# The last expert stage of a fused six-layer kernel, restaged as one pipeline of sixteen items

**Profiler page.** One profiled execution on the slowest core, in us unless ns is written; L12 is line 12 of the kernel. 1 busy time (PEld: TensorE's weight loads), 2 busy tenths in 40 slices (PEclk: granted clock), 3 DMA queues, 4 the chain that ended last, 5 costly groups with the idle time before them and its releaser, 6 DMA issues. The chain is left out here.

```text
span 1196.5 us, 33285 instructions
## 1 busy us (share of the span) xinstructions
PE 895.1 (75%) x13988; PEld 621.6 (52%) x13988; DVE 609.8 (51%) x2092; ACT 425.0 (36%) x750; POOL 266.9 (22%) x305
## 2 busy tenths in 40 slices
PE   5999677776999999986778785888984886019910
PEld 2555356663777777762445454466663664006610
DVE  3454367765555566533656664566664664400011
ACT  2344244422554454422334333344342332104300
POOL 2113021101011101102321220212112551640055
PEclk9799789996999999996988888899996998559965
DMA  7788511114000000002422320000001000113324
GB/s 247 276 285 314 217 41 46 41 37 141 1 2 1 1 1 2 1 1 83 148 93 82 100 73 20 12 22 14 22 23 54 2 1 0 38 59 100 104 73 85
DMA packets 42210, 85.55 MB, mean 72 GB/s; under 512 B 5448, under 2 KB 22472, under 8 KB 41544
## 3 DMA queue, kind: packets, MB, share of 16 engines
q1 hardware_dynamic: 38352, 75.05, 19.2%
q0 software_dynamic: 3712, 8.40, 2.7%
HBM read 68.22 MB, written 8.39 MB: 64 GB/s over the span
## 5 line engine op out<-in xcount | busy, mean ns | idle before, releaser
L193 POOL TENSOR_SCALAR variance<-moments 128x4 f32<-128x4 f32 x64 | 14.6, 229 | 584.4 <-DVE moments L172 583.7
L1109 PEld LDWEIGHTS bank<-ew,f_hidden 128*128 128x128 f32 x1024 | 124.1, 192 | 29.7 <-issue 29.7
L1109 PE MATMUL bank<-ew,f_hidden 128*128 128x128 f32 x1024 | 124.3, 275 | 0.0
L1167 ACT ACTIVATE f_hidden<-bank,small 128x512 f32<-128x512 f32 x128 | 87.2, 687 | 104.4 <-PE bank L1098 103.8
L1098 PE MATMUL bank<-f_zT,ew 128*128 128x512 f32 x256 | 124.2, 609 | 0.0
L1268 DVE SCALAR_TENSOR_TENSOR X<-bank,f_share,X 128x128 f32<-128x128 f32 x256 | 72.0, 344 | 96.0 <-PE bank L1109 96.0
L318 PE MATMUL bank<-KX,qT 32*32 32x128 f32 x2048 | 72.0, 278 | 1.1 <-issue 1.0
L195 POOL TENSOR_TENSOR rstd<-variance,const 128x4 f32<-128x4 f32 x64 | 66.4, 1038 | 5.4 <-POOL variance L193 0.2
L372 ACT COPY ST<-bank 128x512 f32<-128x512 f32 x64 | 37.3, 583 | 83.3 <-PE bank L363 83.3
L318 PEld LDWEIGHTS bank<-KX,qT 32*32 32x32 f32 x2048 | 57.9, 108 | 12.6 <-issue 9.4
L1098 PEld LDWEIGHTS bank<-f_zT,ew 128*128 128x128 f32 x256 | 44.7, 195 | 33.7 <-issue 32.6
(11 more groups left out here) (216 smaller groups left out, 1758.8 us busy)
## 6 DMA issues: line engine op xcount, KB each, us to landing
keysT<-ctxT_dram SPq DMA_DIRECT2D x64, 514.0 KB, 5.9
c_keysN<-ctxN_dram SPq DMA_DIRECT2D x32, 512.0 KB, 5.1
VX<-V SPq DMA_DIRECT2D x64, 72.0 KB
f_w<-g_w_dram SPq DMA_DIRECT2D x16, 256.0 KB, 3.2
ew<-f_w_dram SPq DMA_DIRECT2D x2, 1024.0 KB, 12.1
QX<-qT SPq DMA_DIRECT2D x32, 64.0 KB, 2.0
rowspace_dram<-zeros SPq DMA_DIRECT2D x1, 2048.0 KB, 9.8
f_places<-rowspace_dram SPq DMA_DIRECT2D x8, 256.0 KB, 3.3
```

The source lines that it names most:

```text
L1109: mm = nc.tensor.matmul(bank[6 + k][:, t * D:(t + 1) * D], hidden[:, e % 4, f, t * P:(t + 1) * P], ew2[:, at:at + D], start=(f == 0), stop ...
L1167: nc.scalar.activation(hidden[:, e % 4, f, :], bank[2 + 2 * (e % 2) + f][:, :], ACT.Gelu, bias=W("f_b1")[:, 2 * e + f:2 * e + f + 1]).then ...
```

**Starting point.**

| what | before |
|---|---|
| median of 3 runs | 1197.7 us |
| the profiled execution | 1198.32 us, its span 1196.5 us |
| last stage, from its first VectorE row | 913.9 us to the end |
| TensorE busy over the span | 895.1 us, 75% |
| VectorE, ScalarE, GpSimd busy | 51%, 36%, 22% |
| 961 to 971 us, one group of the first block | TensorE 8.75, VectorE 6.29, ScalarE 3.48, GpSimd 5.91 us busy, granted clock 1.00 |
| 1031 to 1049 us, in the scatters | TensorE 0.00, VectorE 4.36, GpSimd 14.02 us busy |
| residual sum of a group (128x512) on VectorE | 0.68 us |
| one expert, first to first transpose in the steady part | 1099.22 to 1107.25 us |

**Computes.**

```python
x = x + _L1_ffn_ref(_layernorm(x, axis=-1), ...)

residual = x.reshape(S, M)                      # S 4096, M 128
attn_out = layer_norm(residual, attn_nw, attn_nb)
logits = attn_out @ wg                          # 8 experts, capacity 512
gates = jax.nn.softmax(logits, axis=-1)
idx = jnp.argmax(gates, axis=-1)
mask1 = jax.nn.one_hot(idx, E)
locations = jnp.cumsum(mask1, axis=0) - mask1   # rank of a token in its expert
mask1 = mask1 * (locations < capacity)          # tokens beyond it are dropped
# the kept tokens' rows of attn_out go to their expert's places
h = jax.nn.gelu(dispatched @ inter_w + inter_b, approximate=True)     # 128 -> 512
expert_out = h @ output_w + output_b                                  # 512 -> 128
moe_out = gate * expert_out[expert, place]
rh = jax.nn.gelu(attn_out @ res_inter_w + res_inter_b, approximate=True)
res_mlp_out = rh @ res_output_w + res_output_b
coef = jax.nn.softmax(attn_out @ res_coef, axis=-1)
out = res_mlp_out * coef[:, :1] + moe_out * coef[:, 1:] + residual
```

**Change tried.** All five blocks of `experts_1` become one. For each group, one set of statistics serves both norms: GpSimd raises two variances to the power -1/2, VectorE makes the output of both norms from X in one step, and updates X by a gain and an offset. VectorE chooses the expert, TensorE ranks the group's tokens (with the counts of earlier groups), and GpSimd scatters the group's four tiles, straight from the norm's buffer (now three slots), without the affine part, which ScalarE applies after the transpose of the places. `rowspace` has a region of 4096 rows for each expert, so that dropped tokens land beyond the 512 places read. Dropped tokens fetch from a cleared region of `results`. Residual network and experts are sixteen items of one loop. The results are stored by the queue of SyncE, and all 32 gathers are issued into a buffer of their own each. The clearing of `rowspace`, in an earlier stage, is eight DMAs instead of one, and one more for `results`.

```diff
-                        def layernorms(g):
-                            steps.start(g)
-
-                            layernorm(dve, steps, norm0 + 2 * g, lambda t: x_tile(g, t), lambda t: Z1[:, t, :],
-                                      lambda: dve.wait_ge(x_passed, g), z1_ready)
-                            dve.wait_ge(z1_ready, TPG * g + TPG)
-
-                            def z2_free():
-                                dve.wait_ge(z2T_ready, g)
-                                dve.wait_ge(a_scaled, g)
-
-                            layernorm(dve, steps, norm0 + 2 * g + 1, lambda t: Z1[:, t, :], lambda t: Z2[:, t, :],
-                                      z2_free, z2_ready)
-                            steps.end()
-
...
-                        def send(g, s, i):
-                            wait_alone(pool, sending_copied, g + 1)
-                            wait_alone(pool, sent_copied, g + 1)
-                            for t in range(TPG):
-                                nc.gpsimd.indirect_dma_start(
-                                    rowspace[:, :], bass.IndirectOffsetOnAxis(ap=sent[:, s, t:t + 1], axis=0),
-                                    sending[:, s, t, :], None).then_inc(rows_sent[s], 16)
-
-                        pool.wait_ge(places_cleared, 16)
-                        groups(pool, send)
...
+                        def rank(g):
+
+                            pe.wait_ge(onehot_ready, g + 1)
+                            oh = onehot[:, g % 2, :, :].rearrange("p t e -> p (t e)")
+                            n, at = TPG * E1, 64
+                            mm = nc.tensor.matmul(bank[1][:, at:at + n], C("before"), oh, start=True, stop=False,
+                                                  skip_group_check=True)
+                            for shift in range(1, TPG):
+                                mm = nc.tensor.matmul(bank[1][:, at + shift * E1:at + n], C("ones"), oh[:, 0:n - shift * E1],
+                                                      start=False, stop=True, skip_group_check=True)
+                            if g > 0:
+                                pe.wait_ge(sums_ready, 2 * g)
+                                mm = nc.tensor.matmul(bank[1][:, at:at + n], C("ones"),
+                                                      sums[:, (g - 1) % 2, :].unsqueeze(1).to_broadcast([P, TPG, E1]),
+                                                      start=False, stop=True, skip_group_check=True)
+                            mm.then_inc(rank_ready, 1)
+
...
+                        pe.wait_ge(residual_loaded, 32)
+                        transpose(0)
+                        gates(0)
+                        up(0)
+                        transpose(1)
+                        rank(0)
+                        gates(1)
+                        for j in range(ITEMS):
+                            if j < GROUPS - 1:
+                                rank(j + 1)
+                            if j + 1 < ITEMS and j + 1 != GROUPS:
+                                up(j + 1)
+                            if j + 2 < GROUPS:
+                                transpose(j + 2)
+                            down(j, (0, 1))
+                            if j + 2 < GROUPS:
+                                gates(j + 2)
+                            down(j, (2, 3))
+                            if j == GROUPS - 1:
+                                transpose_places(0)
+                                transpose_places(1)
+                                up(GROUPS)
+                            elif GROUPS <= j < ITEMS - 2:
+                                transpose_places(j + 2 - GROUPS)
...
+                        def normalise_x(g):
+                            dve.wait_ge(power_ready, g + 1)
+                            if g >= slots:
+
+                                dve.wait_ge(rows_sent[g % slots], 16 * TPG * (g // slots))
+                                dve.wait_ge(z2T_ready, g - slots + 1)
+                            for t in range(TPG):
+                                nc.vector.tensor_scalar(Z2[:, g % slots, t, :], x_tile(g, t), moments[:, t, 0:1],
+                                                        powers[:, 1, t:t + 1], ALU.subtract, ALU.mult).then_inc(z2_ready, 1)
+
+                        def pass_x(g):
+
+                            dve.wait_ge(gain_ready, 2 * g + 2)
+                            dve.wait_ge(z2_ready, TPG * g + TPG)
+                            for t in range(TPG):
+                                nc.vector.tensor_scalar(x_tile(g, t), x_tile(g, t), gain[:, t:t + 1], offset[:, t:t + 1],
+                                                        ALU.mult, ALU.subtract).then_inc(x_passed, 1)
+
...
+                        def choose(g):
+                            do = doing(gsteps)
+                            gsteps.start(g)
+                            now = tiles_of(g)
+                            dve.wait_ge(gate_ready, g + 1)
+                            do(nc.vector.tensor_copy(logit[:, now, :], bank[1][:, 0:TPG * 10].rearrange("p (t w) -> p t w", w=10)))
+                            do(nc.vector.reduce_max(peak[:, now], logit[:, now, 0:E1], AX_X))
+                            do(nc.vector.tensor_tensor(hit[:, :, :], logit[:, now, 0:E1],
+                                                       peak[:, now].unsqueeze(2).to_broadcast([P, TPG, E1]), ALU.is_equal))
+                            do(nc.vector.tensor_tensor(hit[:, :, :], hit[:, :, :],
+                                                       C("region8").unsqueeze(1).to_broadcast([P, TPG, E1]), ALU.mult))
+                            do(nc.vector.reduce_max(region[:, now], hit[:, :, :], AX_X))
+                            nc.vector.tensor_tensor(onehot[:, g % 2, :, :], hit[:, :, :],
+                                                    region[:, now].unsqueeze(2).to_broadcast([P, TPG, E1]), ALU.is_equal
+                                                    ).then_inc(onehot_ready, 1)
+                            gsteps.end()
+
+                        def assign(g):
+                            now = tiles_of(g)
+                            dve.wait_ge(rank_ready, g + 1)
+                            dve.wait_ge(onehot_ready, g + 1)
+                            nc.vector.tensor_tensor(where[:, :, :], bank[1][:, 64:64 + TPG * E1].rearrange("p (t e) -> p t e", e=E1),
+                                                    onehot[:, g % 2, :, :], ALU.mult).then_inc(assigned, 1)
+                            dve.wait_ge(assigned, 2 * g + 1)
+                            nc.vector.reduce_sum(own[:, now], where[:, :, :], AX_X).then_inc(assigned, 1)
+                            dve.wait_ge(assigned, 2 * g + 2)
+                            nc.vector.tensor_tensor(sent[:, now], own[:, now], region[:, now], ALU.add).then_inc(sent_ready, 1)
+
+                            nc.vector.reduce_sum(group_sum[:, :], onehot[:, g % 2, :, :].rearrange("p t e -> p e t"), AX_X
+                                                 ).then_inc(sums_ready, 1)
+                            dve.wait_ge(sums_ready, 2 * g + 1)
+                            if g == 0:
+                                nc.vector.tensor_copy(sums[:, 0, :], group_sum[:, :]).then_inc(sums_ready, 1)
+                            else:
+                                nc.vector.tensor_tensor(sums[:, g % 2, :], sums[:, (g - 1) % 2, :], group_sum[:, :], ALU.add
+                                                        ).then_inc(sums_ready, 1)
...
+                        moments_of_x(0)
+                        normalise_x(0)
+                        pass_x(0)
+                        moments_of_x(1)
+                        choose(0)
+                        normalise_x(1)
+                        assign(0)
+                        pass_x(1)
+                        for j in range(GROUPS):
+                            if j + 2 < GROUPS:
+                                moments_of_x(j + 2)
+                            if j + 1 < GROUPS:
+                                choose(j + 1)
+                            if j + 2 < GROUPS:
+                                normalise_x(j + 2)
+                            if j + 1 < GROUPS:
+                                assign(j + 1)
+                            if j + 2 < GROUPS:
+                                pass_x(j + 2)
+                            if j == GROUPS - 2:
+                                weights_1()
+                            keep_residual(j)
+                        weights_2()
                         dve.wait_ge(b2_loaded, 16)
-                        experts(dve, step)
+                        dve.wait_ge(end_steps, 11)
+                        for e in range(E1):
+                            add_residual(e)
+                            keep_result(e)
+                        for g in range(GROUPS):
+                            add_fetched(g)
 
...
+                        def powers_of(g):
+                            e1, e2 = 1e-5, 1e-12
```

(186 more changed lines are left out.)

471 lines of the change are left out of this document (174 added, 297 removed).

**Estimate beforehand.** Five barrier-separated steps, each bounded by another engine, TensorE bounding front and experts; 40 us earlier to the expert transposes plus about 5 us from table load, warmer products and barrier gave 45, so 1152 us, 1138 to 1166 in 8 of 10.

**Effect.** The edit saved 2.9% of the run time.

| | before | after |
|---|---|---|
| median, same chip | 1192.86 us (4 runs, 1180.23 to 1199.3) | 1155.34 us (4 runs, 1149.2 to 1163.94) |
| ratio | | 0.971, 95% interval 0.9655 to 0.9764 |
| profiled execution, its span | 1198.32, 1196.5 us | 1157.92, 1156.1 us |
| first row of the last stage | 913.89 us | 910.35 us |
| from there to the first expert transpose | 158.9 us | 127.2 us |

The kernel is 3% faster. Of the 36.8 us, 31.7 come before the experts.

The account below looks back on a forecast made before the run.

Parts of the forecast that it names:

- 66 us between the last residual product and the first expert transpose: Last stage, about 1007 to 1072.8 us: most of this 66 us stretch goes, each group's four scatters issued while the next computes.
- The ring: TensorE's rank product, ahead of its next up product, waits for VectorE's one-hot, made after draining the previous down product.
- 3.9 us of wait: TensorE after each group's down product: 3.6 us for drain, statistics and small operations, about 3.9 with latencies.
- the group's period: Residual network groups in the last stage: some 14 us per group, where it was 10; five periods of 14.2 in the sum.
- the six small operations: VectorE, after residual drain and statistics in each group: 1.4 us with their handshakes, part of TensorE's wait.
- TensorE's own work: TensorE per group: 3.9 + 3.8 + 1.1 us, 0.7 of transposes and about 1.2 of rank products.
- The sum: Last stage: first one-hot about 936 us, six periods to 1020, products to 1032.5, then expert transposes, 40 us earlier than 1072.8.
- a saving of 5 us: One table load less in the open, warmer first expert products, one barrier less before the gather: about 5 us.
- expert rounds: Expert half of the last stage: eight rounds of about 8.0 us stay as they were.
- The other side: Scatters and VectorE's small operations delay each other, four-engine waits add: group 21 us, kernel 1200 us; no separate chance given.

**Why the time came out where the prediction had it.**

**The main cause is the scatters' overlap.** The prediction said that 66 us between the last residual product and the first expert transpose would mostly go, since each group's scatters would be issued while the next is computed. So it was. GpSimd needs 1.26 us for each of 32 indirect DMAs, as before; with them put behind the last ranks again, and all else of the change kept, the kernel took 1199.3 us beside 1201.8 for the kernel before (one run each), and its last stage 281.8 us beside 282.6. With the overlap the stage takes 245.8.

**The ring was there, and ate the rest.** The prediction said that in each group TensorE would wait for a one-hot that VectorE makes only after it has drained TensorE's own last down product and done the statistics: 3.9 us of wait, in a group of 14.2 us where it had been 10.04. The wait was 3.24 us, and the group 15.5 on average over six. With the two orders on TensorE exchanged, so that the up products stand ahead of the rank products, the group took 11.7 us on average and 10.7 at the full clock, and the stage 18.9 us less. The single norm alone made the kernel before 1.1% faster, as TensorE's period in its first block fell from 10.04 to 9.12 us. In the kernel with the ring, the single norm, the routing per group and the single block together were worth only the 0.8 us between 281.8 and 282.6.

**The step that was mis-sized is the group's period.** The prediction's terms don't add up as they stand: the drain, the statistics and the six small operations are 0.7, 1.3 and 1.4 us, which is 3.4 and not 3.6, and a wait of 3.9 with 10.7 us of TensorE's own work gives 14.6 and not 14.2. And it took that work at its time of before, which holds only at the full clock. In the changed kernel the granted clock was 1.00 (2.4 GHz) through the 3.24 us wait, then fell to 0.50 (1.2 GHz) under the up products, which took 47.1 us in all where they had taken 31.5. With the wait filled by products whose result nobody reads, the clock stayed at 1.00, the period was 12.97 us and the stage 14.5 us shorter. So at the full clock the wait was overestimated by 0.7 us and the work by 1.0 (12.97 less 3.24 is 9.7), and what the clock costs, 2.7 us a group (15.41 less 12.72 on average over the five groups whose wait was filled), was left out. These errors have opposite signs, and so the sum was off by only 9 us over six groups. The Trainium skill, in "TensorE: Matmul & The Clock Gate", section "HAM oscillation — how this bites in real kernels", describes this for waits on DMAs: a wait before each block of products makes each block start at the low clock. The trace agrees that it comes once in every group, here behind a wait for VectorE, but not that the block starts so: from 963.3 to 966.3 us, right behind a wait, the clock was 0.74, and only from there to 968.0 was it 0.50.

**The sum.** To the first expert transpose the prediction allows 118.6 us from the stage's start. Measured were 127.2: 1.7 less up to the first one-hot, 9.3 more in the six periods from there to the last one-hot, 1.0 more behind it. Behind the transpose it forecast a saving of 5 us and 5.2 were measured, 3.6 before the gathers and 1.6 in them. But that came about otherwise than it said. It let the expert rounds (one expert's transposes, up and down products) stay at 8.0 us, and they took 8.58, because in each round TensorE waited 0.87 us for ScalarE's copy of places transposed just before. With the places transposed ahead of the down products that wait was gone and a round took 7.45 us. Two things made up for the longer rounds. From the first transpose to the first down product it took 8.4 us instead of 10.7, since TensorE came to the experts at the full clock (1.00 from 1038 to 1042 us, where it had been 0.50 from 1072 to 1076), and from the last down products' start to the first gather 11.0 instead of 13.3.

The stage thus saved 36.8 us, and the median of the whole kernel fell by 37.5, from 1192.86 to 1155.34 us, where 45 were forecast. That the time came out within the range of 1138 to 1166 follows from the mechanism; that it lies only 3 us from the middle value is luck. The prediction took its 45 us from 1197.7, the median of three runs of the kernel before, and a fourth brought that median to 1192.86; taken from 1197.7, the measured saving would have given 1160. The other side, a group of 21 us by contention of scatters and VectorE, did not show: the issues kept their 0.96 us and the small operations their 0.19.

**What to carry to other kernels.**

When phases are merged into one pipeline, the slow serial part (here 32 DMA issues on GpSimd) is gained once, but each engine's order of instructions then decides the period: look for a product that stands in front of independent work and waits for a chain that begins with this engine's own last output. Price such a wait by its length and by what it does to TensorE's clock behind it. And add the terms up once more: a work and a wait that were priced too high hid a good part of the clock's cost here.

**What the runs showed of the hardware.**

In the changed kernel TensorE stood idle in every group (2.7 us, then five times 3.24, then 2.0), and under the up products behind each of these waits the granted clock was down at 0.50 to 0.54. Its four middle groups took 16.3, 14.7, 16.3 and 14.7 us, at a mean clock of 0.79 and 0.88. Three products a group that nobody reads kept it at 1.00 and made the stage shorter by 14.5 us in the trace; the medians differ by 4 us, within what the runs scatter.

The clock fell behind shorter waits too. With the up products put ahead of the rank products, TensorE's longest wait in a group was 1.1 us; in three of five groups the clock stayed at 1.00, and in two it fell, in one of them to 0.53 from 970 to 976 us. What decides between the two, these runs don't show.

While it waits on nothing, GpSimd issues an indirect DMA every 1.26 us whether the other engines are idle or not. Raising 128x8 elements to a power took it 1.66 us where 128x4 took 1.04, so one call for both norms is cheaper than two.
